# A zero fill cut into 64 transfers, and attention divisions moved within a step, in a small language-model tower

**Profile.** How to read it: one execution, slowest core, us unless ns; L and a number is a source line. 1 busy time by engine, 2 the same in 40 slices (tenths; PEclk the granted TensorE clock), 3 DMA queues, 4 the chain that set the end, 5 groups by cost and what they waited for, 6 DMA issues and landing times.

```text
span 4200.6 us, 82283 instructions
## 1 busy us (share of the span) xinstructions
PE 3217.9 (77%) x21496; PEld 2716.7 (65%) x21496; DVE 3114.1 (74%) x9105; ACT 2110.8 (50%) x6246; POOL 987.6 (24%) x1168
## 2 busy tenths in 40 slices
PE   1389999963688888887888878888887877878543
PEld 0268878762577767676776777767677776776422
DVE  5376786637101687988888888888988889897998
ACT  3264474421246556465664656557465564654311
POOL 7311111110221422224222142221323222222000
PEclk9899999976698998989988898888988889897555
DMA  2733233272364534434344343533534344341000
GB/s 87 292 139 125 84 115 124 96 246 70 119 222 145 174 118 129 143 120 156 110 143 130 113 157 102 164 110 123 166 106 155 111 134 134 127 148 38 3 3 3
DMA packets 295812, 523.17 MB, mean 125 GB/s; under 512 B 33051, under 2 KB 170671, under 8 KB 291311
## 3 DMA queue, kind: packets, MB, share of 16 engines
q1 hardware_dynamic: 204463, 410.45, 30.3%
q0 software_dynamic: 21056, 71.35, 4.9%
q10 hardware_dynamic: 69888, 36.72, 2.9%
HBM read 398.84 MB, written 119.54 MB: 123 GB/s over the span
## 4 chain that ended last, share of the span: by engine, by line
PE 33%; issue 14%; ACT 13%; DVE 10%; DMA 2%; POOL 2%; ACTq 1%; DVEq 1%; SPq 0%; POOLq 0%
PE tow_ps_h L1389 7%; PE tow_ps_y L1408 4%; DVE tow_work L1955 4%; DVE tow_best L1949 4%; PE tow_ps_h L1398 4%; ACT tow_p_s L1703 3%; ACT tow_hid L1688 3%; PE tow_ps_x L1459 3%; PE tow_ps_y L1421 2%; PE tow_ps_x L1528 2%; PE tow_ps_x L1479 2%; PE tow_ps_x L1468 2%; PE tow_ps_x L1552 1%; PE tow_ps_x L1560 1%; ACT tow_qk_n L1747 1%
## 5 line engine op out<-in xcount | busy, mean ns | idle before, releaser
L1955 DVE MATCH_REPLACE8 tow_work<-tow_best,tow_work 128x256 f32<-128x256 f32 (+1 forms) x1856 | 983.8, 537 | 0.0
L1949 DVE MAX8 tow_best<-tow_work 128x8 f32<-128x256 f32 (+1 forms) x1856 | 928.7, 542 | 38.4 <-issue 38.4
L1688 ACT ACTIVATE tow_hid<-tow_ps_h,tow_wr 128x128 f32<-128x128 f32 x1984 | 547.8, 377 | 429.6 <-PE tow_ps_h L1389 427.3
L1389 PE MATMUL tow_ps_h<-tow_xs_t,tow_wr 128*128 128x128 f32 x3968 | 620.9, 320 | 108.9 <-DMA tow_wr<-in_wr 48.1
L1389 PEld LDWEIGHTS tow_ps_h<-tow_xs_t,tow_wr 128*128 128x128 f32 x3968 | 580.3, 231 | 140.6 <-issue 96.7
L1408 PE MATMUL tow_ps_y<-tow_wr,tow_hid 128*128 128x128 f32 x3968 | 536.8, 289 | 4.5 <-ACT tow_xs_t L1661 4.5
L1408 PEld LDWEIGHTS tow_ps_y<-tow_wr,tow_hid 128*128 128x128 f32 x3968 | 507.6, 205 | 5.5 <-issue 5.2
L1280 POOL DMA_INDIRECT tow_yg<-scr_xs,tow_pos_g x256 | 251.7, 983 | 216.9 <-DMA scr_xs<-tow_ys 140.2
L1267 POOL DMA_INDIRECT scr_xs<-tow_xr,tow_pos_s x256 | 255.0, 996 | 102.3 <-issue 76.7
L1347 POOL TENSOR_SCALAR tow_pool_tmp<-tow_mv 128x4 f32<-128x4 f32 x16 | 3.6, 222 | 1124.0 <-DVE tow_mv L1926 1124.0
L485 ACT ACTIVATE att_p_s<-att_s_s,att_ntop 128x128 f32<-128x128 f32 x512 | 199.0, 390 | 42.8 <-DVE att_ntop L571 40.0
(11 more groups left out here) (245 smaller groups left out, 6384.2 us busy)
## 6 DMA issues: line engine op xcount, KB each, us to landing
tow_wr<-in_wr SPq DMA_DIRECT2D x496, 514.0 KB, 4.8
att_rel_v<-in_pv SPq DMA_DIRECT2D x128, 256.0 KB, 2.9
scr_xs<-att_zeros POOLq DMA_DIRECT2D x16, 1984.0 KB, 42.0
tow_xs<-scr_xs SPq DMA_DIRECT2D x240, 128.0 KB, 5.1
scr_xs<-tow_ys ACTq DMA_DIRECT2D x240, 128.0 KB, 1.8
att_xg<-scr_xt SPq DMA_DIRECT2D x64, 256.0 KB, 2.7
scr_o<-att_o_t SPq DMA_DIRECT2D x16, 1024.0 KB, 4.9
mix_og<-scr_o SPq DMA_DIRECT2D x16, 1024.0 KB, 7.1
```

The costliest lines, as they stand in the source:

```text
L1389: last = mm(ps_h[n % 2][:, col(c)], wr[:, s % WB, j, col(c)], xs_t[:, s % 2, col(j)], start=True, stop=True)
L1688: last = nc.scalar.activation(hid[:, s % 2, c, j * P:(j + 1) * P], ps_h[n % 2][:, c * P:(c + 1) * P], ACT.Gelu, bias=wr[:, s % WB, j, 2 * ...
L1949: nc.vector.max(best[:, b, :], src[b]).then_inc(sm["found"], 1)
L1955: nc.vector.match_replace(work[:, b, 0:width], best[:, b, :], src[b], GONE).then_inc(sm["cleared"], 1)
```

**Timings so far.**

| | before |
|---|---|
| median of three runs | 4191.27 us (4171.88 to 4192.3) |
| profiled execution: its own time / its span | 4202.43 us / 4200.6 us |
| TensorE busy, granted clock over the span | 3217.9 us (77%), 0.861 |
| VectorE busy | 3114.1 us (74%) |
| ScalarE busy | 2110.8 us (50%) |
| GpSimd busy | 987.6 us (24%) |
| zero filling: transfers, size, median time to landing | 16, 1984.0 KB, 42.0 us |
| 140 to 250 us: TensorE busy, moved by DMA | 55.17 us, 331 GB/s |
| 250 to 340 us: TensorE busy, moved by DMA | 87.44 us, 94 GB/s |
| 2000 to 2800 us: TensorE, VectorE busy | 673.88 us, 682.43 us |

**Computes.**

```python
h = normalise(W.T[tokens] + b)
h = h + attention0(layernorm(h))   # 8 heads of 64, relative positions in the scores and in the values
h = h + experts(layernorm(h))      # 2 shared experts, 4 of 16 routed experts for each token
h = h + attention1(layernorm(h))   # silu, projections, layernorm of q and k, 8 heads of 16
h = h + patterns(layernorm(h))
# attention1, per head:  w = softmax(q @ k.T);  o = w @ v;  silu(o) @ w_o + b_o
# patterns, per token:
a = gelu(x @ input_patterns.T);    a = a where among its 64 largest, else 0         # 512 wide
p = gelu(a @ process_weights.T);   g = softmax(128 largest of p) @ their values     # 256 wide
o = gelu(g @ output_weights.T);    out = (64 largest of o) @ their output_patterns  # 512 wide
```

**Patch.** The zeros are no longer written by 16 transfers ahead of the loop of the first attention, but by 64, one ahead of each group's copies in that loop. A transfer now has 992 rows, laid out as 124 partitions of 8 rows, and the tile of zeros is 124 x 1024 instead of 128 x 3968. In the tower, `attn_divide` of steps 7 to 10 stood behind the first round of its step; now it stands behind all rounds of the step but the last.

```diff
-        zeros = sb("zeros", [P, SLOTS])
+        ZR = G * SLOTS // (NP * G)
+        zeros = sb("zeros", [ZR // 8, 8 * P])
...
             nc.gpsimd.memset(zeros[:, :], 0.0).then_inc(zeros_set, 1)
             pool.wait_ge(zeros_set, ONE + 1)
-            for c in range(G):
-                pool.dma_start(scr["xs"][c * SLOTS:(c + 1) * SLOTS, :].rearrange("(p r) n -> p (r n)", p=P),
-                               zeros[:, :]).then_inc(rows_zeroed, 16)
             with pool.Fori(0, NP) as hp:
 
                 wait_apart(pool, cst, r_ready, hp * NIB)
                 with pool.Fori(0, U) as g:
+                    pool.dma_start(scr["xs"][ds((hp * U + g) * ZR, ZR), :].rearrange("(p r) n -> p (r n)", r=8),
+                                   zeros[:, :]).then_inc(rows_zeroed, 16)
                     for h in range(2):
...
-            pool.wait_ge(rows_zeroed, 16 * G)
+            pool.wait_ge(rows_zeroed, 16 * NP * G)
...
                         if s == OUT + 1:
                             attn_add(a)
-                        if SC + 2 <= s < SC + 6:
-                            attn_divide(a, s - SC - 2)
                     if f is not None:
-                        for i, n in todo[1:]:
+                        for i, n in todo[1:-1]:
                             choose(f, i, n)
+                    if a is not None and SC + 2 <= s < SC + 6:
+                        attn_divide(a, s - SC - 2)
+                    if f is not None and len(todo) > 1:
+                        choose(f, *todo[-1])
```

**Predicted.** The prediction took start contention from the zero filling to lie on the path, since all later stages follow in order. From 4191 us it took 50 us for the fill and 10 us for the tower: 4131 us, between 4100 and 4158.

**Outcome.** Faster: a run takes 0.67% less time than it did.

The changed kernel took 4159.53 us (median of four runs, 4158.01 to 4163.88); the kernel before, with one more run beside these, 4191.78 us (4171.88 to 4194.84). The ratio is 0.9933, with a 95% interval of 0.9905 to 0.9960: faster by 32 us, where 60 us were forecast.

A forecast was written before the change was run, and what follows sets the result against it.

The forecast's parts named there:

- The fill is worth 50 us at the start, on the path: First attention: zero filling delays the first loads; 26 us to the first group, 25 us over the next three, some 50 us.
- The spread transfers give about nothing back: First attention loop: 508 KB of zeros beside each group, 70 GB/s beside 94 GB/s, far under 425 GB/s; about 0 us back.
- The waits before the divisions are mostly moved, and the tower gains 0 to 2 us a pass, 10 us in all: Tower: vector engine waits 126.3 us for divisions over 13 passes, 9.7 us a pass; most only moved, 10 us gained.
- the forecast microsecond: Tower, output layer's rounds: activations end at 2044.57 us, vector engine reached them at 2045.61 us; it can gain 1 us, then waits.
- The failed step: Tower: from 1 us gained at the output layer's rounds to 0 to 2 us a pass, 10 us in all.
- what could go wrong: Tower: late divisions delay aggregation, output activations and later rounds by 4 us in each of 14 passes, 56 us, ending at 4197 us.
- the range: Whole kernel: forecast time between 4100 and 4158 us around 4131 us.

**Why the prediction was half right.**

The main cause of the measured outcome is the zero filling: 16 transfers of 1984 KB no longer compete with the first loads of the first attention. With the fill alone changed the kernel took 4151.9 us against 4203.14 us, and with the same 64 small transfers issued all at once the whole gain was gone (4208.91 us against 4198.24 us).

- *The fill is worth 50 us at the start, on the path.* Right, 51 us in the kernel that changes only this, with an interval from 34 to 58 us. The first copy of probabilities was forecast near 164 us and stood at 162.15 us; three more groups were forecast to take 21.7 us instead of 47.2 us and took 23.1 us. The gain reached the tower whole: its first sum on the vector engine stood at 1216.5 to 1227.2 us in three profiled executions with the fill in one go, and at 1169.8 to 1174.7 us in five with the fill spread.
- *The spread transfers give about nothing back.* Nothing of it shows in the attention: its groups still follow each other every 7.23 us, and GpSimd issues a transfer in 0.52 us of time in which it waited. No run without any filling was made.
- *The waits before the divisions are mostly moved, and the tower gains 0 to 2 us a pass, 10 us in all.* That the waits move was right; that what is left shortens the pass was not. Of 126.3 us of waiting 121.5 us left the divisions, and 133 us came up at three other places; the full pass stayed at 179.3 us. What the vector engine still gained it waited out at the end of the pass, for the expert products: 28.8 and 30.6 us in all in the two profiled executions with early divisions, 44.9 to 49.1 us in four with late ones, some 1.3 us a pass more. In the middle of the pass the forecast microsecond cannot be told from scatter: averaged over the 13 passes, the attention's last sum stands 162.6 and 161.3 us after the start of its pass with early divisions, and 161.1 to 161.8 us with late ones. That the vector engine's work in steps 8 to 10 does not set the pass was shown by cutting 123 us of it between 1500 and 3800 us, which left the full pass at 180.1 us. The failed step is the last one, from a microsecond saved in the middle of a pass to a shorter pass: the forecast counted 10 us for it without asking which engine ends the pass, and the full passes gave nothing.
- *The last attention pass was not looked at.* There TensorE has no expert work, arrives at the aggregation early and waits 4.97 us for the fourth division instead of 1.57 us; the pass takes 151.2 us instead of 146.6 us, and with the fourth division back in its place 146.8 us. The forecast named this mechanism as what could go wrong, but for the full passes, where TensorE arrives so late that the division holds it up little (2.4 us in all from 1400 to 3800 us with the whole change). So the sum held nothing for these 4.6 us.
- *The sum, 4191 - 50 - 10 = 4131 us.* It came out 28.5 us too low, and 4159.53 us lies just above the range. With the divisions alone changed the kernel took 4209.68 us against 4203.14 us: 6.5 us more where 10 us less was forecast, with an interval from -2 to 16 us. The parts add up to a gain of 45 us; the whole change gave 32 us in the first measurement and 41 us in the second. The starting 4191 us, a median of three runs, lay 12 and 7 us under the medians of 17 runs each in the two later sessions. What is left is of the size by which executions of one kernel differ, and these differences go with the clock that TensorE was granted: among 17 executions of the kernel before in one session the fastest took 4176.13 us at 0.865 of the full clock and the slowest 4210.43 us at 0.857, with a correlation of -0.89. Why one execution is granted more than another is not shown.

The transfers of the fill came from GpSimd and the delayed loads from SyncE's queue. The Trainium skill, "DMA: Bandwidth & Descriptors", section "Issuing engines are not separate DMA queues", says that transfers started by the scalar, sync or GpSimd engine run on the same 16 DMA engines and interleave there; this case's trace agrees, with 32.3 us for the position table beside the whole fill and 6.3 us beside the spread one. The Trainium skill says on the same page, section "Queues, rings and completion order", that a DMA engine takes turns between its queues packet by packet. The same load took 20.7 us beside the 64 small transfers issued at once, which would fit, but these also took 33.03 us to issue instead of 8.50 us, so no run here shows that the size is the reason.

What sets the length of a full pass was narrowed and not settled. It is not the vector engine's rounds in steps 8 to 10. The 13 full passes were shortest in the profiled execution where TensorE was granted most in them (2313.9 us at 0.89 of the full clock, with the fill alone changed) and longest where it was granted least (2344.7 us at 0.87, with the fourth division back in its place), which points to TensorE; a kernel with less work on TensorE or ScalarE there was not tried.

**What to carry to other kernels.**

A wait before an engine is worth its length only where that engine also ends the stage: before counting it, follow the engine to its next waits and see whether the time arrives at the end of the pass, or cut some of its work and look whether the pass notices. A bulk write that nobody needs soon should not be issued in one go where a stage makes its first loads; here, spread over a loop in which the DMA engines were 23% busy without it (250 to 320 us before) and 57% with it (180 to 250 us after), it cost nothing that could be seen. And an order tuned for the full passes should be looked at again in the passes that lack one of the overlapped parts.

**What the runs showed of the hardware.**

While the fill was in flight in one go and the DMA engines moved 425 to 433 GB/s (150 to 220 us), a 256 KB load took 9.9 us instead of 2.7 us, and the 512 KB load of the position table 32.3 us instead of 6.3 us. The waiting TensorE was also granted a lower clock: from 160 to 180 us it did nothing and stood at 0.50 of the full clock, the lower of its two levels (1.2 of 2.4 GHz), and over 140 to 250 us, where it was busy for 55.17 of 110 us, it was granted 0.77 on average; after the change it was granted 1.00. Before the change its first pair of products in each of the first five groups took 2.05 to 2.07 us, and 1.13 us from the sixth on; after it the first group's took 2.04 us and the second's already 1.12 us. So the waits made the work between them slower as well.
